# A second attention with dense queries and keys: masked copies on ScalarE, and masks, latents and scatters issued in another order

**Profiler page.** The page is one execution under the profiler, slowest core; times in us unless marked ns, Lnnn a source line. Parts: engine busy times, 40 slices in busy tenths (PEclk is TensorE's granted clock), DMA queues, the critical chain, the costliest instruction groups (busy, mean ns, idle before and its releaser), DMA issues. The chain is left out here.

```text
span 3227.0 us, 67632 instructions
## 1 busy us (share of the span) xinstructions
PE 2987.7 (93%) x21936; PEld 2303.3 (71%) x21937; DVE 2108.6 (65%) x5558; ACT 1431.1 (44%) x2884; POOL 1150.4 (36%) x973
## 2 busy tenths in 40 slices
PE   3999999999999999999859999999999992999998
PEld 1677777777777777777537777777777761999997
DVE  4677777767777777776526777777777765444443
ACT  0444554554454455445404444444444442444443
POOL 3333433443443344344311222222222224444444
PEclk7999999999999999999969999999999995999999
DMA  3333442443343344234221111111111101444444
GB/s 82 92 87 73 101 99 66 95 104 75 81 104 88 72 101 103 64 92 104 49 51 31 37 49 42 36 52 41 37 52 39 39 31 46 73 75 78 76 78 67
DMA packets 161128, 223.14 MB, mean 69 GB/s; under 512 B 30305, under 2 KB 125730, under 8 KB 161074
## 3 DMA queue, kind: packets, MB, share of 16 engines
q1 hardware_dynamic: 135138, 187.50, 23.2%
q0 software_dynamic: 25936, 34.95, 6.9%
HBM read 125.26 MB, written 97.08 MB: 69 GB/s over the span
## 5 line engine op out<-in xcount | busy, mean ns | idle before, releaser
L66 POOL TENSOR_TENSOR vrn<-vsm,inv_root 128x16 f32<-128x16 f32 x64 | 247.1, 3862 | 282.1 <-DVE vsm L844 282.1
L673 ACT ACTIVATE R<-psA 128x1024 f32<-128x1024 f32 x256 | 262.5, 1025 | 167.9 <-PE psA L1158 164.3
L865 DVE TENSOR_TENSOR PR<-R 128x1024 f32<-128x1024 f32 x256 | 320.9, 1254 | 0.0
L2528 POOL DMA_INDIRECT out_rows<-e_y,e_dest x137 | 213.4, 1557 | 290.7 <-DMA out_rows<-e_y,e_dest 205.8
L1907 DVE TENSOR_REDUCE m_nm<-psC 128x4 f32<-128x1028 f32 (+1 forms) x256 | 239.4, 958 | 99.5 <-PE psC L2184 99.4
L1173 PE MATMUL psA<-PR,V 128*64 128x258 f32 x2048 | 283.2, 397 | 0.0
L1785 ACT ACTIVATE m_PT<-psC 128x770 f32<-128x770 f32 x256 | 194.1, 811 | 150.5 <-PE psC L2210 150.5
L678 ACT ACTIVATE oTs<-psA 128x258 f32<-128x258 f32 x256 | 99.2, 387 | 357.9 <-PE psA L1173 352.3
L1218 PE MATMUL psA<-wout,OT 128*128 128x256 f32 x1024 | 244.5, 382 | 0.4 <-DVE OT L907 0.4
L1704 POOL DMA_INDIRECT xg<-tn,idx x124 | 122.4, 987 | 335.5 <-DMA xg<-tn,idx 225.4
L1218 PEld LDWEIGHTS psA<-wout,OT 128*128 128x128 f32 x1024 | 188.5, 191 | 24.6 <-DVE OT L907 0.7
(11 more groups left out here) (423 smaller groups left out, 7774.4 us busy)
## 6 DMA issues: line engine op xcount, KB each, us to landing
ks<-kparts SPq DMA_DIRECT2D x256, 128.0 KB, 3.2
qs<-qparts SPq DMA_DIRECT2D x256, 128.0 KB, 3.6
e_x<-xg SPq DMA_DIRECT2D x143, 129.0 KB
xraw<-in_x SPq DMA_DIRECT2D x66, 256.0 KB
qparts<-qh SPq DMA_DIRECT2D x128, 128.0 KB, 2.4
kparts<-kh SPq DMA_DIRECT2D x64, 128.0 KB, 2.5
kparts<-kl SPq DMA_DIRECT2D x64, 128.0 KB, 2.4
qparts<-ql SPq DMA_DIRECT2D x64, 128.0 KB, 2.4
```

The costliest lines, as they stand in the source:

```text
L66: return pool.tensor_tensor(out, x, e.to_broadcast(list(out.shape)), ALU.pow)
L673: act.activation(R[:, p % 2].rearrange("p a t n -> p t a n"), ps[:, 0:2, :].rearrange("p t (a n) -> p t a n", a=2), ACT.Relu).then_inc(rel ...
L865: dve.tensor_tensor(PR[:, p % 2, :, :, 0:L], R[:, p % 2], R[:, p % 2], ALU.mult).then_inc(prob_done, 1)
L2528: pool.indirect_dma_start(out, bass.IndirectOffsetOnAxis(ap=dest[:, b % XD:b % XD + 1], axis=0), y[:, b % XD], None, compute_op=ALU.add).t ...
```

**Starting point.**

| what | us |
|---|---|
| median of three runs | 3233.44 (3223.12 to 3235.12) |
| the profiled execution | 3228.84 |
| its span | 3227.0 |
| TensorE busy in the span | 2987.7 (93%) |
| VectorE busy | 2108.6 (65%) |
| ScalarE busy | 1431.1 (44%) |
| GpSimd busy | 1150.4 (36%) |

**Computes.**

```python
def _mla(h, Wq, Wdkv, Wuk, Wuv, Wo):          # B, S, D = 32, 257, 256; 16 heads of hd = 16
    q = (h @ Wq).reshape(B, S, HEADS, hd)
    c = h @ Wdkv                              # latent of 128
    k = (c @ Wuk).reshape(B, S, HEADS, hd)
    v = (c @ Wuv).reshape(B, S, HEADS, hd)
    scores = jnp.einsum('bqhd,bkhd->bhqk', q, k) / jnp.sqrt(jnp.asarray(hd, h.dtype))
    scores = jnp.where(causal, scores, -1e9)
    a = jax.nn.softmax(scores, axis=-1)
    out = jnp.einsum('bhqk,bkhd->bqhd', a, v).reshape(B, S, D)
    return out @ Wo

x = x + _mla(_rmsnorm(x, g1), Wq, Wdkv, Wuk, Wuv, Wo)
x = x + _moe(_rmsnorm(x, g2), gate_w, w1, w2)   # 8 experts, the best 2 of each token
```

**Patch.** The weights of the queries and of the keys lose their padding: two matrices of 128 columns hold eight heads each. The heads' order within one puts a head of the first group in the lower 16 rows of each block of 32 partitions and one of the second group in the upper 16. ScalarE copies each product out of PSUM twice, with a factor for each row that is 1 for one group's rows and 0 for the other's (`half`), and with the row of ones added to the keys (`onerow`); so each group still has its own tile of 128 rows. The scores and all that follows them keep their shapes. Two groups are turned back and divided together, in half as many VectorE operations but for the last one. The work between the groups stands in another order on all engines, the output and the logits are split by half of the tokens, the scatters of a sample are issued around the roots, and the tile of normalised rows has two buffers. Waits of the constants that are no longer made are left out here.

```diff
+            for c in range(2):
+                for k in range(KT):
+                    dve.tensor_scalar(v.wqp[:, k, c * P:(c + 1) * P].rearrange("p (h b d) -> p b h d", h=4, b=2),
+                                      wq2[:, k, c * P:(c + 1) * P].rearrange("p (b h d) -> p b h d", b=2, h=4),
+                                      DK ** -0.5, None, ALU.mult)
+                dve.tensor_copy(v.wukp[:, c * P:(c + 1) * P].rearrange("p (h b d) -> p b h d", h=4, b=2),
+                                wuk[:, c * P:(c + 1) * P].rearrange("p (b h d) -> p b h d", b=2, h=4))
...
             dve.tensor_reduce(sums[:], qkw[:].rearrange("p w (h d) -> p w h d", d=DK), AX.X, ALU.add).then_inc(cls_sum, 1)
-            dve.tensor_reduce(v.onerow[:], onesel[:], AX.X, ALU.add)
+            halves = v.ident[:].rearrange("p (h b d) -> p b h d", h=4, b=2)
+            dve.tensor_reduce(v.half[:], halves, AX.XY, ALU.add)
+            for b in range(2):
+                dve.tensor_reduce(v.onerow[:, b:b + 1], halves[:, 1 - b, :, 0], AX.X, ALU.add)
             dve.tensor_reduce(v.ind8[:].rearrange("p (m h) -> p m h", h=2),
                               v.ident[:].rearrange("p (h r m) -> p m h r", h=2, m=4), AX.X, ALU.add)
             dve.wait_ge(cls_sum, 1)
...
-            def copy_keys(j, d, half):
-                act.wait_ge(k_done, 2 * j + half + 1)
-                act.activation(kT[:, d, 2 * half:2 * half + 2, 1:1 + L],
-                               ps[:, BA + half, :].rearrange("p (g n) -> p g n", g=2), ACT.Identity,
-                               bias=v.onerow[:, 0:1]).then_inc(k_copied, 1)
-
-            def copy_queries(j, d, half):
-                act.wait_ge(q_done, 2 * j + half + 1)
-                act.activation(qT[:, d, 2 * half:2 * half + 2, :],
-                               ps[:, BA + half, :].rearrange("p (g n) -> p g n", g=2), ACT.Copy).then_inc(q_copied, 1)
+            def copy_keys(j, d):
+                act.wait_ge(k_done, j + 1)
+                for b in range(2):
+                    act.activation(kT[:, d].rearrange("p (c b) n -> p b c n", b=2)[:, b, :, 1:1 + L],
+                                   ps[:, BA, :].rearrange("p (c n) -> p c n", c=2), ACT.Identity,
+                                   bias=v.onerow[:, b:b + 1], scale=v.half[:, b:b + 1]).then_inc(k_copied, 1)
+
+            def copy_queries(j, d, c):
+                act.wait_ge(q_done, 2 * j + c + 1)
+                for b in range(2):
+                    act.activation(qT[:, d, 2 * c + b, :], ps[:, (BA, BB)[c], 0:L], ACT.Copy,
+                                   scale=v.half[:, b:b + 1]).then_inc(q_copied, 1)
 
...
                 if before:
-                    copy_queries(i, d, 1)
                     copy_output(i - 1, 3)
+                copy_queries(i, d, 1)
                 if behind:
...
                 if behind:
-                    copy_keys(j, e, 0)
+                    copy_keys(j, e)
                 copy_output(i, 1)
+                powers(i, 2)
+                copy_output(i, 2)
+                if behind:
+                    copy_queries(j, e, 0)
+                if before:
+                    token_squares(i, x)
+                powers(i, 3)
                 if behind:
                     copy_values(j, e)
-                if before:
-                    token_squares(i, x)
-                powers(i, 2)
-                if behind:
-                    copy_queries(j, e, 0)
-                copy_output(i, 2)
-                if behind:
-                    copy_keys(j, e, 1)
-                powers(i, 3)
...
-            def normalise(j, d):
+            def unit_rows(j, d):
                 dve.wait_ge(rooted, j + 1)
-                need(dve, kept, 2 * j)
-                for t in range(LT):
-                    dve.tensor_scalar(y[:, t], h2[:, d, t], mv[:, t, 0:1], scale[:, 0, t:t + 1], ALU.subtract,
+                need(dve, kept, 2 * j - 2)
+                for t in range(LT):
+                    dve.tensor_scalar(y[:, d, t], h2[:, d, t], mv[:, t, 0:1], scale[:, 0, t:t + 1], ALU.subtract,
                                       ALU.mult).then_inc(y_done, 1)
+
+            def gained_rows(j, d):
                 need(dve, hn_T, j)
                 dve.wait_ge(y_done, LT * j + LT)
                 for t in range(LT):
-                    dve.scalar_tensor_tensor(hn[:, t], y[:, t], scale[:, 1, t:t + 1], v.g1[:], ALU.mult,
+                    dve.scalar_tensor_tensor(hn[:, t], y[:, d, t], scale[:, 1, t:t + 1], v.g1[:], ALU.mult,
                                              ALU.mult).then_inc(hn_done, 1)
...
+            def divide(i, d, c):
+
+                n, pair = 2 * i + c, slice(2 * c, 2 * c + 2)
+                dve.wait_ge(own_exp, 2 * n + 2)
+                dve.tensor_tensor(add[:, :, 1], vlast[:, d, 8 * c:8 * c + 8].rearrange("p (g h) d -> p g h d", g=2),
+                                  ownp[:, pair].unsqueeze(3).to_broadcast([P, 2, 4, DK + 1]),
+                                  ALU.mult).then_inc(add_done, 1)
                 dve.wait_ge(back_done, n + 1)
                 dve.wait_ge(add_done, n + 1)
-                out = ps[:, bank, 0:L].rearrange("p (t h r) -> p t h r", t=LT, h=4)[:, :, :, 0:DK + 1]
-                dve.tensor_tensor(ow[:, g % 2], out, add[:, g % 2], ALU.add).then_inc(ow_done, 1)
+                out = ps[:, (BA, BB)[c], :].rearrange("p (n r) -> p n r", r=32)[:, :, 0:DK + 1]
+                dve.tensor_tensor(ow[:], out, add[:].rearrange("p g t h r -> p (g t h) r"), ALU.add).then_inc(ow_done, 1)
                 dve.wait_ge(ow_done, n + 1)
-                dve.reciprocal(rec[:, g % 2], ow[:, g % 2, :, :, DK]).then_inc(rec_done, 1)
+                dve.reciprocal(rec[:], ow[:, :, DK]).then_inc(rec_done, 1)
                 dve.wait_ge(rec_done, n + 1)
-                dve.tensor_tensor(on[:, :, 4 * DK * g:4 * DK * (g + 1)].rearrange("p t (h d) -> p t h d", h=4),
-                                  ow[:, g % 2, :, :, 0:DK], rec[:, g % 2].unsqueeze(3).to_broadcast([P, LT, 4, DK]),
-                                  ALU.mult).then_inc(on_done, 1)
+                for b in range(2):
+                    g = 2 * c + b
+                    dve.tensor_tensor(on[:, :, 4 * DK * g:4 * DK * (g + 1)].rearrange("p t (h d) -> p t h d", h=4),
+                                      ow[:, 8 * b:8 * b + 8, 0:DK].rearrange("p (t h) d -> p t h d", t=LT),
+                                      rec[:, 8 * b:8 * b + 8].rearrange("p (t h) -> p t h", t=LT).unsqueeze(3).to_broadcast(
+                                          [P, LT, 4, DK]), ALU.mult).then_inc(on_done, 1)
 
...
             def sample(i, d, before, behind):
                 j, e = i + 1, 1 - d
-                maxima(i, 0, (lambda i: place(i, d)) if before >= 2 else None)
+                maxima(i, 0)
                 lower_queries(i, d, 0)
                 if before:
-                    divide(i - 1, e, 2)
-                    divide(i - 1, e, 3)
-                if behind:
-                    class_keys(j, e)
-                if before:
+                    divide(i - 1, e, 1)
                     norm_tokens(i, e, v.xcls if before == 1 else x)
-                maxima(i, 1)
+                maxima(i, 1, (lambda i: place(i, d)) if before >= 2 else None)
                 lower_queries(i, d, 1)
                 if before >= 2:
                     give_slots(i, d)
+                if behind == 2:
+                    norm_stats(i + 2, d)
                 if behind:
                     last_value(j, e)
+                maxima(i, 2)
+                lower_queries(i, d, 2)
+                if behind:
+                    class_keys(j, e)
                 if behind == 2:
-                    norm_stats(i + 2, d)
+                    unit_rows(i + 2, d)
+                divide(i, d, 0)
                 if before:
                     result(i - 1, e)
-                maxima(i, 2, read_logits if before else None)
-                lower_queries(i, d, 2)
+                maxima(i, 3, read_logits if before else None)
+                lower_queries(i, d, 3)
                 if before:
                     choose(i)
-                divide(i, d, 0)
-                maxima(i, 3)
-                lower_queries(i, d, 3)
-                divide(i, d, 1)
                 if behind == 2:
-                    normalise(i + 2, d)
+                    gained_rows(i + 2, d)
                 if before:
                     mean_square(i)
 
...
-            def keys(j, half):
+            def keys(j):
                 pe.wait_ge(cT_done, j + 1)
-                if half:
-                    need(pe, on_done, 4 * j - 3)
-                else:
-                    need(pe, zT_done, j - 1)
-                for n in range(2):
-                    g = 2 * half + n
-                    last = pe.matmul(ps[:, BA + half, n * L:(n + 1) * L], v.wukp[:, g * P:(g + 1) * P], cT[:, 1:SEQ],
+                need(pe, zT_done, j - 1)
+                for c in range(2):
```

(155 more changed lines are left out.)

108 lines of the change are left out of this document (39 added, 69 removed).

**Predicted.** TensorE's queue was taken to bound the second attention. From 3233 us, 85 of removed work came off and 13 of net waits came back: 3161, rounded up to 3163 us for the less dense first and last samples; range 3130 to 3197.

**Effect.** The kernel now needs 2.8% less time.

| what | before | after |
|---|---|---|
| median of four runs, us | 3229.13 (3223.12 to 3235.12) | 3137.89 (3136.80 to 3139.85) |
| ratio | | 0.9718 (0.9695 to 0.9741) |
| span of the profiled execution, us | 3227.0 | 3138.1 |
| first to last: latent's last values of sample 0 to the router's last count, us | 1676.8 to 2686.3: 1009.5 | 1677.1 to 2590.0: 912.9 |
| last count to the first expert matmul, us | 2686.3 to 2736.6: 50.3 | 2590.0 to 2648.2: 58.2 |

The kernel is 2.8% faster, 91 us. The second attention lost 96.6 us; the passage from it to the experts became 7.9 us longer; the stages before and behind are as they were. The kernel before has one run more here than ahead of the prediction, so its median is 3229.13 us in place of 3233.44.

The account below looks back on a forecast made before the run.

Parts of the forecast that it names:

- TensorE sets the pace, so work taken from it is time: Second attention: TensorE is busy 95 to 97% at full clock, so work taken from its queue comes off the time.
- The size of the removed work, 2.65 us a sample and 85 us: Second attention's query and key matmuls: dense weights save 1.7 and 0.95 us a sample, 85 us in 32 samples.
- The net of the waits, 0.4 us a sample lost and 13 us in all: Second attention: new waits of 1.0 us less removed waits of 0.6 us a sample, 13 us slower in all.
- New waits: Last group's gap holding the values alone, and VectorE work crowding the last maxima: 1.0 us a sample lost.
- removed ones: Old TensorE waits in the second attention that the new order takes away: 0.6 us a sample gained.
- The old wait that the prediction counted: First group's gap between scores and maxima transposes, better filled by half of the queries; removed waits priced at 0.6 us.
- The gap before the next scores that holds the values alone: Last group of a sample: only the values fill TensorE's gap; part of the 1.0 us of new waits.
- The crowding of VectorE ahead of the last maxima: Last group: divisions and the output sum on VectorE crowd the maxima; part of the 1.0 us of new waits.
- ScalarE has room for the masked copies: Second attention: ScalarE, 46% busy, has room for the extra masked copies; no time was added for them.
- Joined divisions save VectorE 0.9 us a sample: Second attention: joining the divisions saves VectorE, 71% busy, some 0.9 us; no term of its own in the sum.

**Why the prediction was right, and where it was off.**

It forecast 3163 us, within 3130 to 3197, and 3137.89 was measured, by a ratio of 0.9718 (0.9695 to 0.9741). Direction and range held; the gain was 91 us where 70 were forecast. That the time lies well inside the range is in part luck: the waits were misjudged by some 27 us one way, and a loss of 7.9 us behind the stage, of which nothing was said, went the other way. Without that loss the time would have been about 3130 us, the lower end of the range.

**TensorE sets the pace, so work taken from it is time: right.** TensorE is busy for 97% of the second attention after the change as for 96% before, at the full granted clock. The main cause of the gain is the query and key work that TensorE no longer does, 2.6 us of 5.86 in each of 32 samples. With this part of the change alone, in the old order, the kernel took 3181.81 us against 3224.43, and the stage became 51.8 us shorter.

**The size of the removed work, 2.65 us a sample and 85 us: right.** Timelines with and without the doubled matmuls give 0.86 us for each of two query calls (0.97 against 1.83) and 0.87 for the keys (0.86 against 1.73), 2.59 us a sample, 82.9 us in 32. By the slots of the kernel before itself, 5.29 us against 2.79, it is 2.50 us.

**The net of the waits, 0.4 us a sample lost and 13 us in all: wrong in sign.** This is the step that failed. New waits were priced at 1.0 us and removed ones at 0.6. The stage lost 96.6 us, 13.7 more than the work that was removed, so waits fell by 0.43 us a sample. Two kernels measured the parts. With each query and key matmul doubled, the new order by itself made the stage 30.4 us shorter, 0.95 us a sample. Taking the doubled matmuls out again then gained 66.2 us of 82.9, so 0.52 us a sample came back. Taken the other way round, the dense weights in the old order gave 0.97 us a sample back, and the new order then took 44.8 us, 1.40 a sample. Either way the order removed more than the 0.6 assumed.

The slots of TensorE's queue, from the start of one group to the start of the next, show where. These are us a sample, the means of 22 to 25 samples between 1800 and 2500 us of each trace:

| | before | dense weights, old order | new order, doubled matmuls | after |
|---|---|---|---|---|
| queries and keys | 5.29 | 2.80 | 5.39 | 2.79 |
| masks ahead of the scores | 2.40 | 2.94 | 2.84 | 2.90 |
| transposes of the maxima | 2.54 | 2.74 | 1.48 | 1.85 |
| masks of the keys | 2.72 | 2.72 | 2.33 | 2.33 |
| the whole sample | 30.60 | 28.85 | 29.56 | 27.40 |

The first four rows hold 3.08 of the 3.20 us that a sample became shorter. In 32 samples of this kind that would be 102 us; the stage, with its less dense first and last samples, lost 96.6.

- The old wait that the prediction counted is right: in the first group, now behind half of the queries, the transposes of the maxima take 0.24 us in place of 0.84, which is the 0.6.
- It left two others out. The counts and the logits now stand between VectorE's last maxima and the mask of the keys, and cover the time in which VectorE lowers the queries: the mask takes 0.54 to 0.58 us there, in three of four groups, where all four took 0.68 to 0.69, 0.39 us a sample. And the third group's transposes take 0.43 us in place of 0.61.
- The gap before the next scores that holds the values alone, which the prediction feared, is real: its mask takes 1.03 us against 0.53. ScalarE's exponentials end last there. All four masks ahead of the scores grew by 0.50 us together.
- The crowding of VectorE ahead of the last maxima, feared as well, is there and small: in the last group the transposes take 0.56 us against 0.46 before, and 0.22 where the doubled queries cover them. With one more VectorE operation of 0.68 us ahead of the last maxima the kernel took 3156.34 us and the stage 17.1 us more, 0.53 a sample. So the mechanism was right, and gap and crowding together cost 0.6 us against the kernel before, where 1.0 was priced.

**The gain from both parts is more than their sum.** The stage lost 51.8 us by the dense weights in the old order, 30.4 by the order with the old work, and 96.6 by both, 14.4 more than 82.2. Each is one trace, and the runs of the kernel before are spread over 16 us, so the size is rough; the three ratios, 0.9858, 0.9907 and 0.9718, point the same way. The slots show what is shared: each part by itself lengthens the masks ahead of the scores, by 0.54 and 0.44 us a sample, and both together by 0.50, so that the wait for the exponentials is paid once.

**ScalarE has room for the masked copies: right.** It is busy for 53% of the time, and in one sample it stood idle for 0.29 to 1.80 us ahead of each group's exponentials, until TensorE's lowered scores were there, so the copies did not hold them up. TensorE waits for the exponentials in every group all the same: the weight loads of the masks ahead of the scores waited 35.9 us for them in 700, 1.4 us a sample, against 8.8 us, 0.4 a sample, before.

**Joined divisions save VectorE 0.9 us a sample: right, but hidden.** Four divisions took 4.07 us of VectorE a sample and two joined ones take 3.12. VectorE's busy time per sample stayed at 21.5 us (495.4/23 and 547.6/25.5). Two comparisons of the expert choice grew from 0.28 us each to 0.92 and 0.69, 1.04 us together, since they now coincide with GpSimd's work on the normalised rows. With that work cut to 16 of 512 columns they took 0.28 us each and the kernel 3133.76 us: what was slow lay off the path.

**Nothing was said of the passage to the experts, and 7.9 us of the stage's gain went there.** The router's last count came 96.3 us earlier, and the first expert matmul 88.4. GpSimd's last scatter took 8.74 us in place of 0.99, because it was issued 0.14 us behind the first of seven VectorE subtractions, not 0.18 us ahead of it, and the clearing of the tails, the unused rows behind each expert's tokens, waits for it. In the traces of six kernels, three with the scatter ahead have a passage of 50.2 to 50.6 us and three with it behind one of 58.2 to 58.6. With one idle VectorE operation ahead of the subtractions, three of four runs took 3128.26 to 3131.14 us, and one, in which a GpSimd subtraction fell on VectorE's, 3143.57; the kernel before ran 4.7 us faster beside them than beside the kernel after, and only the long run has a trace. So the link from the late scatter to the lost 7.9 us rests on the traces, and that the idle operation mends it is not shown.

**What to carry to other kernels.**

Where one engine is full, count the work that is removed, and then price every gap between it and the engines it waits for, in slots from one start to the next, because waits inside a group are drawn as busy (the weight loads, listed apart, show many of them). Removed work was filler as well, and what its removal is worth depends on what else stands in the gaps: here 51.8 us of 82.9 in the old order and 66.2 in the new. Look at the seams between stages too, where a few tenths of a microsecond of arrival can decide on several.

**What the runs showed of the hardware.**

GpSimd and VectorE hold each other up. VectorE comparisons with two inputs in SBUF took 920 and 691 ns beside GpSimd's operations on SBUF and 283 and 284 ns without them. In one sample the first of them was started at 2012.24, 0.02 us behind GpSimd's addition of 1.27 us, and took 1.41 us. The Trainium skill, "SBUF — State Buffer", section "SBUF: two separate sides", says that the two engines share a pair of ports as an exclusive lock, also for VectorE operations with two SBUF inputs against a GpSimd operation that reads SBUF, and that whoever starts first keeps it for the whole instruction. The comparisons agree: 1.41 us is a little under the 1.25 left of the addition and the 0.28 of a comparison by itself.

The same page, in its box on VectorE blocking a DMA, says that a DMA issued by GpSimd can't have its descriptors written while VectorE runs an operation in a two-port performance mode. The subtractions here are `tensor_tensor` operations with two float32 inputs in SBUF, and the scatter was held up beside them: it took 8.74 us in place of 0.99. Whether descriptors are the reason is not shown. It was more than one instruction's wait: the scatter ended at 2629.22, 0.86 us behind the end of all seven subtractions (2628.36), each of which took about 1.2 us. And a GpSimd subtraction that started 0.38 us ahead of VectorE's took 9.40 us in place of 2.35, so in that case to be first did not help; it ended at 2631.95, and VectorE's seventh subtraction, beside it, took 3.35 us. Why GpSimd comes in only after six or seven of VectorE's instructions was not tried.
